# Recurrent products of a two-layer LSTM/RNN kernel: the pair (128 columns, 64 columns) becomes three matmuls of 64 columns

### What is the reference?

```python
# layer 0, an LSTM over t;  Wx0, Wh0: 512 x 2048
xz = einsum('ntd,dk->ntk', x, Wx0) + b0
z = xz[:, t] + h @ Wh0
i, f, o, g = sigmoid(ai), sigmoid(af), sigmoid(ao), tanh(ag)     # z split in four: ai, af, ao, ag
c = f * c + i * g
h = o * tanh(c)
x = x + hs                                                       # hs: all the h
# layer 1, a plain RNN over t;  Wx1, Wh1: 512 x 512
h = tanh(x[:, t] @ Wx1 + b1 + h @ Wh1)
x = x + hs
```

### Which lines change?

`recurrent_products` does three matmuls of 64 columns for each slice of inputs: upper weights by the state's upper half, upper weights by its lower half, lower weights by its upper half. All go into the same 64 PSUM columns. `add_products` is one VectorE instruction in place of two. The PSUM tiles `ps_ig` and `ps_fo` are half as large; two of the banks that came free serve the first input products, which used `ps_fo`.

```diff
-        ps_ig = psum("ps_ig", [P, 2 * C, 2, N])
-        ps_fo = psum("ps_fo", [P, 2 * C, 2, N])
-        ps_rnn = psum("ps_rnn", [P, C, 2, N])
+        ps_ig = psum("ps_ig", [P, 2 * C, N])
+        ps_fo = psum("ps_fo", [P, 2 * C, N])
+        ps_rnn_bank = psum("ps_rnn", [P, 2 * C, N])
+        ps_rnn = ps_rnn_bank[:, 0:C, :]
         ps_proj = [psum(f"ps_proj{i}", [P, 512]) for i in range(2)]
+        ps_first = [psum(f"ps_first{i}", [P, 512]) for i in range(2)]
...
-            def add_products(z, z_lo, products, unscale, inputs, lo_ready, count, ready):
-
-                nc.vector.scalar_tensor_tensor(z_lo[:, :, :], products[:, :, 1, :], unscale, inputs,
-                                               ALU.mult, ALU.add).then_inc(lo_ready, 1)
-                dve.wait_ge(lo_ready, count)
-                nc.vector.scalar_tensor_tensor(z[:, :, :], products[:, :, 0, :], unscale,
-                                               z_lo[:, :, :], ALU.mult, ALU.add).then_inc(ready, 1)
+            def add_products(z, products, unscale, inputs, ready):
+
+                nc.vector.scalar_tensor_tensor(z[:, :, :], products[:, :, :], unscale, inputs,
+                                               ALU.mult, ALU.add).then_inc(ready, 1)
...
             def recurrent_products(result, weights, columns, parts):
 
-                for k in range(C):
-                    hi, lo = (w[:, k, columns:columns + P] for w in weights)
-                    both, upper = parts[:, k, :, :].rearrange("p v n -> p (v n)"), parts[:, k, 0, :]
-                    whole, first = result.rearrange("p v n -> p (v n)"), result[:, 0, :]
-                    if k < C - 1:
-                        nc.tensor.matmul(whole, hi, both, start=(k == 0), stop=False)
-                        nc.tensor.matmul(first, lo, upper, start=False, stop=False)
-                    else:
-                        nc.tensor.matmul(first, lo, upper, start=False, stop=False)
-                        last = nc.tensor.matmul(whole, hi, both, start=False, stop=True)
+                terms = [(k, w, v) for k in range(C) for w, v in ((0, 0), (0, 1), (1, 0))]
+                for n, (k, w, v) in enumerate(terms):
+                    last = nc.tensor.matmul(result, weights[w][:, k, columns:columns + P], parts[:, k, v, :],
+                                            start=(n == 0), stop=(n == len(terms) - 1))
                 return last
```

More of the change, by code:

```diff
@@ L179, in build @@
         ident = sb("ident", [P, P])
-        z_lo_ig, z_ig = sb("z_lo_ig", [P, 2 * C, N]), sb("z_ig", [P, 2 * C, N])
-        z_lo_fo, z_fo = sb("z_lo_fo", [P, 2 * C, N]), sb("z_fo", [P, 2 * C, N])
+        z_ig, z_fo = sb("z_ig", [P, 2 * C, N]), sb("z_fo", [P, 2 * C, N])
         gate_i, gate_g, gate_f, gate_o = (sb(f"gate_{g}", [P, W]) for g in "igfo")
@@ L190, in build @@
         h_parts = sb("h_parts", [P, C, 2, N], F16)
-        rnn_z_lo, rnn_z = sb("rnn_z_lo", [P, C, N]), sb("rnn_z", [P, C, N])
+        rnn_z = sb("rnn_z", [P, C, N])
         rnn_h = sb("rnn_h", [P, W])
@@ L218, in build @@
         rnn_unscale_h, rnn_unscale_first = sb("rnn_unscale_h", [P, 1]), sb("rnn_unscale_first", [P, 1])
-        ps_ig = psum("ps_ig", [P, 2 * C, 2, N])
-        ps_fo = psum("ps_fo", [P, 2 * C, 2, N])
-        ps_rnn = psum("ps_rnn", [P, C, 2, N])
+        ps_ig = psum("ps_ig", [P, 2 * C, N])
+        ps_fo = psum("ps_fo", [P, 2 * C, N])
+        ps_rnn_bank = psum("ps_rnn", [P, 2 * C, N])
+        ps_rnn = ps_rnn_bank[:, 0:C, :]
         ps_proj = [psum(f"ps_proj{i}", [P, 512]) for i in range(2)]
+        ps_first = [psum(f"ps_first{i}", [P, 512]) for i in range(2)]
         ps_turn = psum("ps_turn", [P, C, P])
[L228 to L231, removed]
+        prologue_banks = ps_proj + ps_first
+        ps_h0 = ps_rnn
+        ps_bias = ps_ig[:, 0, 0:M0 + C]
         PIECES_TO = {"wx0": G, "wh0": 2 * G, "wx1": 2 * G + C, "wh1": 2 * G + 2 * C}
@@ L264, in build @@
         ig_done, fo_done, rnn_done = sem("ig_done"), sem("fo_done"), sem("rnn_done")
-        z_lo_ready = sem("z_lo_ready")
-        rnn_z_lo_ready = sem("rnn_z_lo_ready")
         z_ig_ready, z_fo_ready = sem("z_ig_ready"), sem("z_fo_ready")
@@ L700, in lstm_step @@
                 dve.wait_ge(ig_done, t + 1)
-                add_products(z_ig, z_lo_ig, ps_ig, unscales[:, 0:1], xz[k.parity][:, 0:2 * C, here],
-                             z_lo_ready, 2 * t + 1, z_ig_ready)
+                add_products(z_ig, ps_ig, unscales[:, 0:1], xz[k.parity][:, 0:2 * C, here], z_ig_ready)
                 if k.first:
@@ L708, in lstm_step @@
                 dve.wait_ge(fo_done, t + 1)
-                add_products(z_fo, z_lo_fo, ps_fo, unscales[:, 1:2], xz[k.parity][:, 2 * C:4 * C, here],
-                             z_lo_ready, 2 * t + 2, z_fo_ready)
+                add_products(z_fo, ps_fo, unscales[:, 1:2], xz[k.parity][:, 2 * C:4 * C, here], z_fo_ready)
                 if k.first:
@@ L752, in rnn_sum @@
                 dve.wait_ge(rnn_done, r + 1)
-                add_products(rnn_z, rnn_z_lo, ps_rnn, (rnn_unscale_first if first else rnn_unscale_h)[:, :],
-                             rxz[:, :, q * N:(q + 1) * N], rnn_z_lo_ready, r + 1, rnn_z_ready)
+                add_products(rnn_z, ps_rnn, (rnn_unscale_first if first else rnn_unscale_h)[:, :],
+                             rxz[:, :, q * N:(q + 1) * N], rnn_z_ready)
             def rnn_state(r):
@@ L917, in rnn_products @@
                 for m in range(C):
-                    last = recurrent_products(ps_rnn[:, m, :, :], wh1, m * P, rnn_parts)
+                    last = recurrent_products(ps_rnn[:, m, :], wh1, m * P, rnn_parts)
                 last.then_inc(rnn_done, 1)
@@ L971, in blocks @@
                             for m in chunks:
-                                last = recurrent_products(result[:, m - chunks[0], :, :], wh0,
+                                last = recurrent_products(result[:, m - chunks[0], :], wh0,
                                                           GATE_COLUMNS[m], h_parts)
```

### Where does the old version spend its time?

How to read it: one execution, slowest core, us unless ns; L and a number is a source line. 1 busy time by engine, 2 the same in 40 slices (tenths; PEclk the granted TensorE clock), 3 DMA queues, 4 the chain that set the end, 5 groups by cost and what they waited for, 6 DMA issues and landing times.

```text
span 1879.3 us, 65970 instructions
## 1 busy us (share of the span) xinstructions
PE 1789.4 (95%) x28821; PEld 1694.3 (90%) x28821; DVE 1217.6 (65%) x2695; ACT 815.8 (43%) x1761; POOL 19.4 (1%) x45
## 2 busy tenths in 40 slices
PE   3899999999999999999999999999999999999997
PEld 3889989989899898998989899898998989989996
DVE  6876666666566666666666666566666656666656
ACT  3544434444344443444444434443444434444443
POOL 1000000000000000000000000000000000000000
PEclk9999999999999999999999999999999999999999
DMA  6200000000000000000000000000000000000001
GB/s 204 69 13 13 14 25 24 24 25 2 25 24 24 25 24 2 24 24 25 24 2 24 25 24 24 18 9 25 25 24 25 15 12 25 24 25 13 7 9 36
DMA packets 15900, 48.38 MB, mean 26 GB/s; under 512 B 2244, under 2 KB 2264, under 8 KB 15640
## 3 DMA queue, kind: packets, MB, share of 16 engines
q1 hardware_dynamic: 15560, 44.06, 8.2%
q10 hardware_dynamic: 80, 0.13, 0.0%
HBM read 27.40 MB, written 16.78 MB: 24 GB/s over the span
## 4 chain that ended last, share of the span: by engine, by line
PE 90%; DVE 6%; issue 3%; ACT 1%; POOL 0%; DVEq 0%; POOLq 0%; ACTq 0%
PE ps_proj L875 42%; PE ps_ig L886 9%; PE ps_fo L886 9%; PE ps_ig L887 5%; PE ps_fo L887 5%; PE ps_rnn L886 4%; PE ps_ig L890 3%; PE ps_fo L890 3%; PE ps_rnn L887 2%; PE ps_ig L889 2%; PE ps_fo L889 1%; PE ps_turn L907 1%; PE ps_rnn L890 1%; PE ps_turn L898 1%; PE ps_rnn L889 1%
## 5 line engine op out<-in xcount | busy, mean ns | idle before, releaser
L875 PE MATMUL ps_proj<-x_hi,wx_hi 128*128 128x256 f16 x2016 | 550.5, 273 | 9.9 <-DVE wx_lo L621 9.2
L875 PE MATMUL ps_proj<-x_lo,wx_hi 128*128 128x256 f16 x2016 | 550.5, 273 | 0.0
L875 PE MATMUL ps_proj<-x_hi,wx_lo 128*128 128x256 f16 x2016 | 550.5, 273 | 0.0
L886 PE MATMUL ps_ig<-h_parts,wh_hi 128*128 128x128 f16 x3072 | 367.3, 223 | 44.6 <-issue 39.5
L887 PE MATMUL ps_ig<-h_parts,wh_lo 128*128 128x64 f16 x3072 | 361.5, 196 | 0.0
L886 PE MATMUL ps_fo<-h_parts,wh_hi 128*128 128x128 f16 x3072 | 355.2, 220 | 0.0
L887 PE MATMUL ps_fo<-h_parts,wh_lo 128*128 128x64 f16 x3072 | 351.7, 193 | 0.1
L886 PEld LDWEIGHTS ps_ig<-h_parts,wh_hi 128*128 128x128 f16 x3072 | 293.6, 100 | 47.7 <-issue 44.9
L886 PEld LDWEIGHTS ps_fo<-h_parts,wh_hi 128*128 128x128 f16 x3072 | 288.0, 98 | 0.1
L887 PEld LDWEIGHTS ps_ig<-h_parts,wh_lo 128*128 128x128 f16 x3072 | 279.9, 100 | 0.0
L887 PEld LDWEIGHTS ps_fo<-h_parts,wh_lo 128*128 128x128 f16 x3072 | 274.0, 98 | 0.0
(11 more groups left out here) (128 smaller groups left out, 3659.7 us busy)
## 6 DMA issues: line engine op xcount, KB each, us to landing
x_rows<-in_x SPq DMA_DIRECT2D x64, 256.0 KB, 3.9
out<-arena SPq DMA_DIRECT2D x64, 256.0 KB
arena<-in_Wx SPq DMA_DIRECT2D x5, 1024.0 KB, 10.3
arena<-in_Wh SPq DMA_DIRECT2D x5, 1024.0 KB, 14.2
h_rows<-in_h ACTq DMA_DIRECT2D x1, 128.0 KB, 2.7
bias_rows<-in_b SPq DMA_DIRECT2D x3, 2.0 KB
bias_rows<-in_b SPq DMA_DIRECT2D x1, 4.0 KB
```

Of the source, the lines that this page charges most:

```text
L875: last = nc.tensor.matmul(result, weights[w][:, k, columns:columns + P], moving(v, k), start=(n == 0), stop=(n == len(terms) - 1))
L886: nc.tensor.matmul(whole, hi, both, start=(k == 0), stop=False)
```

### How long did it take before?

| | before |
|---|---|
| time, median of 3 runs | 1877.17 us (1876.12 to 1880.77) |
| span of the profiled execution | 1879.3 us |
| PE busy, matmuls | 1789.4 us (95%), 28821 |
| PEld busy | 1694.3 us (90%) |
| DVE busy | 1217.6 us (65%) |
| ACT busy | 815.8 us (43%) |
| chain that ended last | PE 90%, DVE 6%, issue 3%, ACT 1% |
| matmuls of `recurrent_products`, 128 columns | 4096 `ps_ig`, 4096 `ps_fo`, 2048 `ps_rnn` |
| matmuls of `recurrent_products`, 64 columns | 4096 `ps_ig`, 4096 `ps_fo`, 2048 `ps_rnn` |
| mean granted TensorE clock | 0.990 |

### What was expected?

The prediction took TensorE to bound the kernel nearly everywhere, busy 95% of the span. It summed 1877.2 + 32.8 (extra matmuls) - 5 (VectorE additions in the last block) = 1905 us, with a range of 1896 to 1917 us.

### Faster or slower?

The kernel now needs 3.8% more time.

The kernel after takes 1950.59 us (median of 4 runs, 1948.07 to 1951.65) against 1877.17 us: ratio 1.0383, 95% interval 1.0369 to 1.0398. It is 73 us slower. The ratios in this text are taken over all fast runs of both kernels, so they differ slightly from the quotients of the medians. The spans, 1879.3 and 1947.8 us, are those of one profiled execution of each kernel, and lie 68.5 us apart.

What follows compares the result with a forecast made beforehand.

Steps and rivals of the forecast that it cites:

- TensorE bounds the kernel, so its extra matmuls are on the path: On TensorE, nearly everywhere: 10,240 pairs become triples, 3.2 ns more each, 32.8 us more, nearly all on the path.
- The 88.2 ns: Forecast pace of a triple, from 11 triples of the last input products, 1866.63 to 1867.60 us; a pair takes 85.0 ns.
- The rival of the prediction: On TensorE, triples run at the pair's 85.0 ns, giving 1872 us; chances stated: faster 0.03, within 0.3% 0.04.
- The idle time put down to issue stays as it was: On TensorE, after each turn of the loop: existing idle time put down to issue, 39.5 us in total, with no added term.
- the risk: After each loop turn, TensorE, with a third more instructions, might run short of them; an upward risk without a size.
- TensorE's clock has no term in the sum: On TensorE: the prediction named no change of clock and gave it no time in 1877.2 + 32.8 - 5.
- VectorE's savings count only in the last block, 5 us: Last block, from 1838 us on: dropped additions take 6.0 us off the chain, 5 us counted; elsewhere savings become idle time.

### Why was the prediction wrong?

The prediction was 1905 us with a range of 1896 to 1917 us, slower with a chance of 0.93; the direction held, the size didn't (1950.59 us). The main cause of the loss: longer code moved the loop's start on TensorE to 13 instructions ahead of the end of a 256-instruction piece, which gave a second pause of 2.7 us after each of the loop's 13 jumps back. The pauses grew by 36.7 us of the 68.5 us between the spans, and 35.0 us of that are the second pauses. The new matmuls with 16 more instructions ahead of the loop took 1915.66 us; the old ones with 128 more took 1929.96 us, and with 144 more 1878.84 us, where the kernel before had 1878.38 us. In these runs the added instructions do the same small transposes again and nothing else is changed.

Point by point:

- **TensorE bounds the kernel, so its extra matmuls are on the path: right, and mis-sized.** Predicted: 10,240 slices by 3.2 ns, 32.8 us. Measured: 87.49 against 85.01 ns, 2.48 ns, 25.4 us. The 88.2 ns came from 0.97 us over 11 triples, read from a timeline in steps of 0.01 us, which alone leaves it open by 0.9 ns. The steady-state pair shows the same term: (85.01 - 80.0) / 2 = 2.5 ns a matmul over its columns at 2.4 GHz, and a triple has one matmul more. The rival of the prediction, that a triple runs at the pair's pace (1872 us), falls by the same numbers. The Trainium skill, "TensorE: Matmul & The Clock Gate", section "Wait — 56ns, not 53.3ns?", has this as a fixed cost of about 2.5 ns per matmul at full clock; this case's traces agree.
- **The idle time put down to issue stays as it was, with a risk that a faster use of instructions adds to it: this is the step that failed.** The sum left the 39.5 us untouched, and the risk was tied to the rate. With 253 instructions left in the piece the new matmuls wait 42.0 us in 13 pauses, at the same rate, and the old matmuls with 13 left have 26 pauses. It is a matter of place. The rate counts only through the time that the instructions left in the piece last. The pause that each jump back already had was a sign that the loop's code is brought anew, and what the code's length does to the place of its start was not asked.
- **TensorE's clock has no term in the sum, so it was put at nothing: wrong, and the smaller part of the miss.** The half-clock cost in the loop (half of the time at half clock outside the pauses) went from 13.0 to 26.8 us, 13.8 us. With the second pause removed it was still 24.1 us. The kernel before showed a mean granted clock of 0.990, and no reason was given why it should stay.
- **VectorE's savings count only in the last block, 5 us: right in kind, too large for that block, and placed too narrowly.** Of 245 us less VectorE work, what can be seen is this: the parts ahead of and behind the loop got 3.4 us shorter though their 1,280 triples cost 3.2 us more (by 2.48 ns), so about 6.6 us were saved. Some 2.3 us of it (0.5 + 704 triples by 2.48 ns) lie behind the loop, where matmuls took over the chain (the 48 for `ps_rnn` and the 96 each for `ps_ig` and `ps_fo`), and about 4.3 us ahead of it, which the prediction left out. Of these some 0.4 us are shorter waits at the very start, for ScalarE and GpSimd, and the banks that the first input products got may have a share. No run here separates VectorE's part alone; this is read from the two traces.

The sum with the measured terms, for the spans: 1879.3 + 36.7 (pauses) + 25.4 (matmuls) + 13.8 (clock) - 6.6 (put down to VectorE) = 1948.6 us, against 1947.8 us.

How the pause comes about, as the traces read: after a jump back TensorE waits about 3 us for the piece with the loop's start. The trace has a transfer of 16384 bytes in this time, and the next one begins 0.3 to 0.5 us after the loop has started again, in every jump of every run. Where there is a second pause, work goes on 2.6 to 3.3 us after that start (996.33 to 999.23 us in one turn of the kernel after, 2.90 us). The instructions at hand must last that long. The 141 that the kernel before has left last for 70 matmuls, by 42.5 ns 3.0 us: just enough. Thirteen don't, whichever form the matmuls have. By the same working (an estimate, no run tested it) 141 would not be quite enough for the new matmuls: 70 by 29.2 ns are 2.0 us. The Trainium skill, "Advanced Engine Details and Errata", section "ISA Cache", says that a line of the instruction cache is 16 KB, or 256 instructions; the transfers of 16384 bytes agree with it, and so does the pause that moved to the 38th product when 192 instructions were put ahead.

What stays open: with one pause a turn the new form still has a half-clock cost of 24.1 us where the old form has 13.0 us (10.2 us in the run with 144 instructions more). Every such stretch in the loop follows a pause, but no run here tells why the clock falls after more of them, or for longer, in the new form. Without the second pause the old form has 17.8 us less of this cost (28.0 to 10.2 us, with 128 and with 144 instructions more), and the new form only 2.7 us less (26.8 to 24.1 us). So of the 32.4 us between the spans of the new form with one pause a turn and the kernel before (1911.7 and 1879.3 us), 25.4 us are the matmuls, 11.1 us the clock, 2.2 us the somewhat longer single pauses, and some 6.6 us are given back, put down to VectorE; why the clock takes its part is not shown.

### What carries over to other kernels?

Where a long loop's jump back shows a pause put down to issue, count the instructions from the loop's start to the next multiple of the piece that the instruction queue moves, on the engine that bounds: here sixteen instructions more or less ahead of the loop made 35 us in the new form and 51 us in the old, by that alone. A few harmless instructions ahead of the loop test it, and can settle it. Before a change is judged by its time, look whether such a pause has come or gone; here half of the loss came through the length of the code ahead of the loop, and not through the work that the change adds or saves. And one matmul more for the same columns costs 2.5 ns at full clock each time, so adding columns to one matmul is cheaper than a second matmul, even where the engine beside it gets 245 us of freedom that nobody waits for.

### What did the runs show of the hardware that had not been expected?

- The place of a loop in TensorE's instruction stream: 128 more instructions ahead of the loop made 1929.96 us, and 144 more 1878.84 us, with the same work.
- Work added ahead of the loop made the kernel after faster: 1950.59 us without, 1915.66 us with 16 more instructions. The instruction transfers fell by 13 (344 to 331), one for each jump back; yet with 192 more instructions there are 332, and the second pause is still there.
- A shorter pause need not bring its own length. With 192 more instructions ahead of the loop the pauses fell by 11.4 us (79.0 to 67.6 us), but the half-clock cost rose by 7.5 us (26.8 to 34.3 us), and the span fell by 5.2 us (1947.8 to 1942.6 us).
